# Mixing of blocks 1 to 3 on four row tiles of TensorE, with the banks of latents and gate exchanged for it

## What was changed

Blocks 1 to 3 are mixed with 32x32 matrices straight from `agg`, each on the row tile of TensorE (`tile_position=(g * C, 0)`) that has its 32 partitions: 64 matmuls of 32x128 weights and 32 streamed columns take the place of 16 of 128x128 and 128. Each group of sequences g writes bank g (0 to 3). GpSimd's filling of `mix` falls away. The latents move from banks 0 and 1 to 6 and 4, the gate from 2 to 5, with other waits; VectorE adds the bias once all mixing is done.

```diff
--- before.py
+++ after.py
@@ -60,9 +60,8 @@
 
 
     UP_BANK = [m % WB for m in range(IC)]
-    LAT_BANK = [0, 1]
-    GATE_BANK = 2
-    MIX_BANK = [3, 5, 7, 0]
+    LAT_BANK = [6, 4]
+    GATE_BANK = 5
     MIX0_BANK = [5, 4, 5, 4]
 
     x_v = x.rearrange("(n g) c h -> (g c) n h", g=G)
@@ -117,7 +116,7 @@
         rstd = sb("rstd", [P, 1])
 
 
-        agg = sb("agg", [P, NT, C])
+        agg = sb("agg", [P, 2 * TB, C])
         mix = sb("mix", [P, TB, P])
         agg_b = sb("agg_b", [P, NB * C])
         affine_sb = sb("affine_sb", [P, 2, HID])
@@ -185,6 +184,8 @@
         GATE = ps[:, GATE_BANK, 0:P].rearrange("p (t r) -> p t r", t=TB)
         AGGB_ROWS = ps[0:NB, 2, 0:C]
 
+        MIXED = ps[:, 0:G, :].rearrange("p g (c t r) -> p c g t r", c=HC, t=TB)
+
         Q = [ps[:, 6, :], ps[:, 7, :]]
 
         def shared(t):
@@ -195,7 +196,7 @@
 
         def last_shared(half):
 
-            return [shared(TB - 1), ps[:, LAT_BANK[0], :]][half][:, 0:HID // 2]
+            return [shared(TB - 1), ps[:, 0, :]][half][:, 0:HID // 2]
 
 
         mlp_loaded = sem("mlp_loaded")
@@ -255,7 +256,6 @@
         down_hi_ready = sem("down_hi_ready")
         down_lo_ready = sem("down_lo_ready")
 
-        mix_ready = sem("mix_ready")
         mix_done = sem("mix_done")
         h_ready = sem("h_ready")
         h_kept = sem("h_kept")
@@ -370,16 +370,6 @@
             nc.gpsimd.tensor_tensor(fc1_lo[:, :, :], fc1_raw, fc1_hi[:, :, :].bitcast(fp32),
                                     ALU.subtract).then_inc(fc1_lo_ready, 1)
 
-            def next_mix(b):
-                pool.wait_ge(mix_done, HC * (b + 1))
-                pool.wait_ge(xbeta_ready, b + 1)
-                pool.wait_ge(next_agg_ready, b + 1)
-                for g in range(G):
-                    if g > 0:
-                        pool.wait_ge(mix_ready, G * b + g)
-                    r = slice(g * C, (g + 1) * C)
-                    nc.gpsimd.tensor_copy(mix[r, :, r], agg[r, bass.ds((b + 1) * TB, TB), :]).then_inc(mix_ready, 1)
-
             def x_plus_beta(b):
                 pool.wait_ge(x_loaded, 16 * (b + 1))
                 wait_past(pool, final_done, TB * b)
@@ -397,8 +387,6 @@
             pool.wait_ge(down_lo_ready, 2)
             def pool_block(b):
                 x_plus_beta(b)
-                next_mix(b)
-                pool.wait_ge(mix_ready, G * (b + 1))
                 inverse_deviations(b)
 
             pool_block(0)
@@ -587,9 +575,10 @@
                                         ALU.subtract).then_inc(q_lo_ready, 1)
 
             def mix_bias(b, c):
-                dve.wait_ge(mix_done, HC * b + c + 1)
-                nc.vector.tensor_tensor(h_sum[c], ps[:, MIX_BANK[c], :],
-                                        agg_b[:, bass.ds(b * TOK, TOK)], ALU.add).then_inc(h_ready, 1)
+                dve.wait_ge(mix_done, HC * (b + 1))
+                nc.vector.tensor_tensor(h_sum[c].rearrange("p (t g r) -> p g t r", g=G, r=C), MIXED[:, c, :, :, :],
+                                        agg_b[:, bass.ds(b * TOK, TOK)].rearrange("p (t g r) -> p g t r", g=G, r=C),
+                                        ALU.add).then_inc(h_ready, 1)
 
             def first_mix_low(c):
                 dve.wait_ge(h_hi_ready, c + 1)
@@ -600,8 +589,6 @@
                 if isinstance(b, int) and b == 0:
                     dve.wait_ge(attP_copied, 1)
                     dve.wait_ge(mix0_act, 2)
-                else:
-                    dve.wait_ge(mix_ready, G * b)
                 nc.vector.tensor_tensor(
                     next_terms, weight_T[:, :, :].unsqueeze(1).to_broadcast([P, TB, C, K]),
                     att_P[:, bass.ds((b + 1) * TB, TB), :].unsqueeze(2).to_broadcast([P, TB, C, K]),
@@ -609,7 +596,7 @@
 
             def sum_aggregate(b):
                 dve.wait_ge(next_terms_ready, b + 1)
-                nc.vector.tensor_reduce(agg[:, bass.ds((b + 1) * TB, TB), :], next_terms, AX.X, ALU.add).then_inc(next_agg_ready, 1)
+                nc.vector.tensor_reduce(agg[:, TB:2 * TB, :], next_terms, AX.X, ALU.add).then_inc(next_agg_ready, 1)
 
             def mix_low(b, c):
                 dve.wait_ge(h_hi_ready, HC * b + c + 1)
@@ -723,15 +710,11 @@
                     q_low(m - 4)
             latent_low(0)
             dve.wait_ge(aggb_loaded, 16)
-            mix_bias(1, 0)
-            mix_bias(1, 1)
+            for c in range(HC):
+                mix_bias(1, c)
             top_two(0)
-            mix_low(1, 0)
-            mix_bias(1, 2)
-            mix_low(1, 1)
-            mix_bias(1, 3)
-            mix_low(1, 2)
-            mix_low(1, 3)
+            for c in range(HC):
+                mix_low(1, c)
             for t in range(TB):
                 normalise(0, t)
             with dve.Fori(1, NBLK - 1) as b:
@@ -742,15 +725,11 @@
                     if m == 4:
                         sum_aggregate(b)
                 latent_low(b)
-                mix_bias(b + 1, 0)
-                mix_bias(b + 1, 1)
+                for c in range(HC):
+                    mix_bias(b + 1, c)
                 top_two(b)
-                mix_low(b + 1, 0)
-                mix_bias(b + 1, 2)
-                mix_low(b + 1, 1)
-                mix_bias(b + 1, 3)
-                mix_low(b + 1, 2)
-                mix_low(b + 1, 3)
+                for c in range(HC):
+                    mix_low(b + 1, c)
                 for t in range(TB):
                     normalise(b, t)
             for m in range(IC):
@@ -811,11 +790,17 @@
             fold_expert(0, 1, 1).then_inc(q_done, 1)
             fold_expert(1, 0, 0)
 
-            def mix_chunk(b, c, bank):
-                for t in range(TB):
-                    last = nc.tensor.matmul(ps[:, bank, t * P:(t + 1) * P],
-                                            x_cur[:, t, c * P:(c + 1) * P], mix[:, t, :], start=True, stop=True)
-                last.then_inc(mix_done, 1)
+            def mix_block():
+
+                for c in range(HC):
+                    for t in range(TB):
+                        for g in range(G):
+                            r = slice(g * C, (g + 1) * C)
+                            last = nc.tensor.matmul(MIXED[:, c, g, t, :], x_cur[r, t, c * P:(c + 1) * P],
+                                                    agg[r, TB + t, :], start=True, stop=True,
+                                                    tile_position=(g * C, 0))
+                            if c == HC - 1 and t == TB - 1:
+                                last.then_inc(mix_done, 1)
 
             def first_mix_chunk(c):
                 for t in range(TB):
@@ -884,10 +869,16 @@
                         last = up_chunk(m, c)
                     last.then_inc(up_done, 1)
 
-            def latent_product(b):
+            def latent_product(b, first_block=False):
                 for lc in range(LC):
                     cols = slice(lc * P, (lc + 1) * P)
-                    pe.wait_ge(relu_done, IC * b + WB + lc + 1)
+                    if not first_block:
+                        pe.wait_ge(y_done, TB * b)
+                    elif lc == 0:
+                        pe.wait_ge(q_lo_ready, 1)
+                    else:
+                        pe.wait_ge(h_lo_ready, HC)
+                        pe.wait_ge(h_kept, HC)
                     for c in range(HC):
                         last = three_products(ps[:, LAT_BANK[lc], :], fc1_hi[:, c, cols], fc1_lo[:, c, cols],
                                               h_hi[:, c, :], h_lo[:, c, :], c == 0, c == HC - 1)
@@ -895,7 +886,6 @@
 
             def gate_product(b):
 
-                pe.wait_ge(relu_done, IC * b + WB + LC + 1)
                 pe.wait_ge(h_kept, HC)
                 last = [None] * G
                 for c in range(HC):
@@ -912,8 +902,10 @@
                     rows = slice(t * P, (t + 1) * P)
 
                     wait_past(pe, y_done, TB * b + max(t - 1, 0))
-                    if t == 1 and not last_block:
-                        pe.wait_ge(h_ready, HC * b + 3)
+                    if t == 1:
+                        if first_block:
+                            pe.wait_ge(q_lo_ready, LC)
+                        pe.wait_ge(gate_copied, b + 1)
                     for lc in range(LC):
                         if t == 0:
                             pe.wait_ge(lat_hi_ready, LC * b + lc + 1)
@@ -946,24 +938,14 @@
                     pe.wait_ge(fc1_lo_ready, 1)
                 else:
                     up_product(b)
-                latent_product(b)
+                latent_product(b, first_block)
                 gate_product(b)
                 if not last_block:
 
                     pe.wait_ge(x_loaded, 16 * (b + 2))
-                    pe.wait_ge(mix_ready, G * (b + 1))
+                    pe.wait_ge(next_agg_ready, b + 1)
                     pe.wait_ge(relu_done, IC * (b + 1))
-                    mix_chunk(b + 1, 0, MIX_BANK[0])
-                    if first_block:
```

(10 more changed lines are left out.)

## The computation

```python
agg_w = jnp.einsum('bk,koi->boi', att, weight)          # one 32x32 matrix per sequence
agg_b = att @ bias_k
h = jnp.einsum('boi,bih->boh', agg_w, x) + agg_b[:, :, None]   # the mixing
top = sum of the two largest of (h @ gate_w)            # 8 experts
shared = relu(h @ up_w)**2 @ down_w                     # 512 -> 1024 -> 512
routed = ((h @ fc1_w) @ expert_w * top) @ fc2_w         # 512 -> 256 -> 256 -> 512
out = x + layernorm(shared + routed, gamma, beta)
```

## Where the time went without the edit

| | |
|---|---|
| median of 3 runs | 262.7 us (259.57 to 263.29) |
| time of the profiled execution | 259.19 us |
| its span | 257.4 us |
| mean granted TensorE clock | 0.995 of full speed |
| TensorE matmul busy | 249.4 us, 97% |
| TensorE weight load busy | 208.2 us, 81% |
| VectorE busy | 152.9 us, 59% |
| ScalarE busy | 82.6 us, 32% |
| GpSimd busy | 46.3 us, 18% |
| share of TensorE in the chain that ended last | 93% |

### Its profile

One profiled execution on the slowest core, in us unless ns is written; L12 is line 12 of the kernel. 1 busy time (PEld: TensorE's weight loads), 2 busy tenths in 40 slices (PEclk: granted clock), 3 DMA queues, 4 the chain that ended last, 5 costly groups with the idle time before them and its releaser, 6 DMA issues.

```text
span 257.4 us, 3504 instructions
## 1 busy us (share of the span) xinstructions
PE 249.4 (97%) x1295; PEld 208.2 (81%) x1295; DVE 152.9 (59%) x258; ACT 82.6 (32%) x140; POOL 46.3 (18%) x45
## 2 busy tenths in 40 slices
PE   8899999999999999999999999999999999999991
PEld 7588888888888888888888888888888888788890
DVE  2776599954448984554446984374444953414464
ACT  4684757521113434321111443331111355211110
POOL 1303083001115310001113501001111700001111
PEclk9999999999999999999999999999999999999997
DMA  7996105001111310001100230000111100001111
GB/s 218 357 359 258 68 0 167 1 0 43 41 41 41 118 47 0 3 0 41 42 24 19 80 121 0 0 0 0 41 41 43 41 0 0 3 0 41 41 43 42
DMA packets 9916, 15.60 MB, mean 61 GB/s; under 512 B 944, under 2 KB 4400, under 8 KB 9904
## 3 DMA queue, kind: packets, MB, share of 16 engines
q1 hardware_dynamic: 9600, 15.40, 16.9%
q10 hardware_dynamic: 304, 0.04, 0.1%
HBM read 11.23 MB, written 4.20 MB: 60 GB/s over the span
## 4 chain that ended last, share of the span: by engine, by line
PE 93%; issue 2%; DVE 2%; POOLq 0%; POOL 0%; DVEq 0%
PE ps L837 27%; PE ps L839 27%; PE ps L838 27%; PE ps L816 4%; PE ps L769 2%; PE ps L904 2%; PE ps L822 1%; PE ps L774 1%; DVE relu_sq L571 0%; DVE agg L575 0%; POOLq L78 0%; POOL rstd L393 0%; PE ps L826 0%; DVE stats L666 0%; DVE y_buf L664 0%
## 5 line engine op out<-in xcount | busy, mean ns | idle before, releaser
L838 PE MATMUL ps<-down_lo,sq_hi 128*128 128x512 f32 (+1 forms) x136 | 51.2, 377 | 0.0
L839 PE MATMUL ps<-down_hi,sq_lo 128*128 128x512 f32 (+1 forms) x136 | 51.2, 376 | 0.0
L837 PE MATMUL ps<-down_hi,sq_hi 128*128 128x512 f32 (+1 forms) x136 | 51.2, 376 | 0.0
L837 PE MATMUL ps<-h_hi,up_hi 128*128 128x512 f32 x128 | 50.1, 391 | 0.0
L838 PE MATMUL ps<-h_lo,up_hi 128*128 128x512 f32 x128 | 49.8, 389 | 0.0
L839 PE MATMUL ps<-h_hi,up_lo 128*128 128x512 f32 x128 | 49.8, 389 | 0.0
L393 POOL TENSOR_TENSOR rstd<-mv,half 128x1 f32<-128x1 f32 x16 | 15.7, 984 | 158.9 <-DVE mv L671 153.5
L493 ACT ACTIVATE relu_sq<-ps 128x512 f32<-128x512 f32 x32 | 19.1, 598 | 61.6 <-PE ps L839 48.4
L664 DVE TENSOR_TENSOR y_buf<-ps,y_buf 128x512 f32<-128x512 f32 x15 | 10.4, 692 | 47.7 <-PE ps L839 47.7
L637 DVE CAST sq_hi<-relu_sq 128x512 fp32r<-128x512 f32 x32 | 22.5, 703 | 20.6 <-ACT relu_sq L495 20.0
L510 ACT ACTIVATE y_buf<-ps,top 128x512 f32<-128x512 f32 x16 | 11.0, 689 | 69.8 <-PE ps L839 69.8
(11 more groups left out here) (118 smaller groups left out, 292.5 us busy)
## 6 DMA issues: line engine op xcount, KB each, us to landing
x_cur<-in_x_dram SPq DMA_DIRECT2D x4, 1024.0 KB, 5.3
out_dram<-late SPq DMA_DIRECT2D x15, 256.0 KB, 2.0
late<-in_down_w_dram SPq DMA_DIRECT2D x4, 512.0 KB, 5.1
late<-in_up_w_dram SPq DMA_DIRECT2D x3, 512.0 KB, 9.2
experts_sb<-in_experts_dram SPq DMA_DIRECT2D x1, 768.0 KB, 4.6
agg_b<-aggb_dram SPq DMA_DIRECT2D x1, 768.0 KB, 4.4
latents_sb<-in_latents_dram SPq DMA_DIRECT2D x1, 528.0 KB, 5.1
late<-in_up_w_dram SPq DMA_DIRECT2D x2, 256.0 KB, 6.3
```

The source lines that it names most:

```text
L837: nc.tensor.matmul(dst, a_hi, b_hi, start=first, stop=False)
L838: nc.tensor.matmul(dst, a_hi, b_lo, start=False, stop=False)
L839: return nc.tensor.matmul(dst, a_lo, b_hi, start=False, stop=last)
```

## On the chip

The kernel now needs 3.9% more time.

| | before | after |
|---|---|---|
| median of 10 runs | 262.81 us (258.92 to 263.29) | 270.61 us (267.88 to 273.86) |
| profiled execution | 259.19 us | 270.39 us |
| its span | 257.4 us | 268.6 us |
| its mean granted TensorE clock | 0.995 | 0.983 |
| TensorE matmul busy | 249.4 us | 258.3 us |

The change made the kernel slower, ratio 1.0388 with a 95% interval of 1.0323 to 1.0453; it leaves out executions over 1.5% above the fastest of their kernel, some of those of before, which is why it exceeds the quotient of the medians, 1.030. Over twelve executions of after the mean clock was 0.966 to 0.983, six of them at 0.966; over eight of before 0.993 to 0.997. The profiled execution of after, at 0.983, is thus one of those whose clock fell least.

The account below looks back on a forecast made before the run. The prediction took TensorE, busy 97% of the span, to bound the kernel. To 262.7 us it added 3.75 us for the wait in block 0 and 0.6 us for three mixings, giving 267.1 us, range 263 to 285 us.

Parts of the forecast that it names:

- Mixing stays about as long, 3.8 us, because four row tiles load their weights side by side: Mixing on TensorE in three blocks: overlapping weight loads give 3.8 us against 3.59 us, +0.2 us each, +0.6 us.
- The exchanged banks cost 3.75 us in block 0: Latent product in block 0: waits for bank 6, holding the folded expert, from 39.85 to 43.60 us, +3.75 us.
- Nothing else costs time; the sum is the wait and the mixing, 267.1 us: Whole kernel: only the block 0 wait, +3.75 us, and the mixing, +0.6 us, are added to 262.7 us.
- The strongest way to a clear slowdown is that weight loads go one after another, 299 us: Mixing: loads of different row tiles don't overlap, 14.3 us, +10.7 us a block, +32 us in all, about 299 us.
- The chances, nearly even between no change and slower: Whole kernel: faster by over 2% 0.04, within 2% 0.46, slower by over 2% 0.50.
- The later bias additions and new waits cost nothing: Later blocks: new waits were met long before; bias additions after all mixing have the down product's 26 us.
- GpSimd's copies: Filling of `mix` on GpSimd: the copies it loses ended no wait of TensorE, so nothing is gained.

## Review

### Why the prediction was wrong

The measured cause first. 267.1 us was forecast and 270.6 us measured, against 262.8 us before. The change costs time in two ways, and saves none. Moving the latents to banks 6 and 4 makes TensorE wait 3.44 us in block 0 for VectorE to take the folded expert out of bank 6, and its clock then falls to half speed for 3.4 us of the latent product. With that exchange of banks alone the kernel took 267.2 us beside 261.7 us. Mixing on 32-row tiles in one stretch of 3.7 us makes the clock fall to half speed at the end of some of the mixings, 1.5 us each, though TensorE never waits there. With row tiles kept and the wait taken out it took 266.8 us; with the mixing also cut in two pieces it took 263.6 us. In the profile of the changed kernel the stretch with the wait is 3.58 us longer, the half clock costs 3.26 us and the longer mixing 0.36 us, together 7.2 us of the 7.8 us between the medians. The medians can't be taken apart more finely than that: the ten runs of the kernel before alone lie between 258.9 and 263.3 us.

- *Mixing stays about as long, 3.8 us, because four row tiles load their weights side by side.* Right in size, 3.71 us at full clock against 3.59 us before, 128 passes at 29 ns, and right in that the loads overlap. The "TensorEngine Tiling (Array Packing)" page of the Trainium skill, section "Tiling Modes", says that different tiles can load weights and multiply in parallel; this trace agrees, as its 128 loads, one after the other at the 112 ns of a full mixing pass, would have taken 14.3 us. The page "TensorE: Matmul & The Clock Gate" of the Trainium skill, section "LDWEIGHTS (loading the stationary operand)", says that a 32x128 weight load takes as long as a 128x128 one; the trace agrees, 187 ns against 192 ns in the record. That the loads set the pace of 29 ns is not shown: the gate matmuls, with loads of 8 columns only, have passes 28 ns apart, so it may as well be a shortest distance between passes that doesn't depend on the load.
- *The exchanged banks cost 3.75 us in block 0.* Right in place, cause and nearly in size: 3.58 us between the two profiles, 3.94 us with the exchange alone.
- *Nothing else costs time; the sum is the wait and the mixing, 267.1 us.* This is the step that failed: it took every matmul behind the wait and behind the mixing at full clock, a term put at nothing. The half clock cost 3.26 us in the profile of the changed kernel, nearly the 3.5 us by which the forecast was short. Of that, 1.73 us lay in block 0 (2.86 us with the exchange of banks alone) and 1.53 us at the mixing of block 3; with the wait taken out it came at two mixings of three. Over twelve executions of the changed kernel the mean clock was 0.966 to 0.983, against 0.993 to 0.997 for the kernel before. The profiled one, 0.983, was a mild one: at 0.966, as six of the twelve had it, an estimate from the mean clocks is about 7.8 us lost by the falls instead of 3.3 us. The wait was priced as idle time and not as a cause of slow time after it, and the narrow matmuls by their duration alone.
- *The strongest way to a clear slowdown is that weight loads go one after another, 299 us.* It didn't come about. The wait and the mixing alone, 3.9 us in the profiles, are 1.5%; what made the slowdown clear was the clock, which the prediction had not named.
- *The chances, nearly even between no change and slower.* They leaned the right way, but the 0.46 on a time within 2% rested on the missing term. That 270.6 us lies within the stated 263 to 285 us is luck: the upper part of that range was meant for loads that overlap only partly, and not for the clock.
- *The later bias additions and new waits cost nothing.* Right: besides that in block 0, TensorE's only wait is one of 1.2 us at the very start, which the kernel before has too. (The down product with the routed part lasts 27.3 us in the profile before, not 26.)

GpSimd's copies of 5.6 us in all (46.3 to 40.7 us busy) were saved, where nothing waited for them.

What stays open: whether the clock answers to the few streamed columns, the 32 rows or the gate matmuls ahead of them, and why it fell at some mixings and not at others; no run varied these alone. Only the length of the stretch was varied, by one cut in the middle. Nor is it shown what makes the start of the program 3.9 us longer in some executions, or that the change has no part in it.

### What to carry to other kernels

When TensorE bounds a kernel, price a new idle gap of a few microseconds at more than its length (3.4 us cost 1.7 us more here, 3.8 us cost 2.9 us more), and look at the granted clock behind it. A busy row doesn't protect the clock: if small tiled matmuls must be used, spread them between full ones and weigh what each cut costs, here 0.35 us a block against 1.55 us for a fall. Before a result is moved to another bank, look up when that bank's last reader is done in the first round too, where the schedule differs from the loop's. And take executions with the same start-up, or leave the start-up out, before two profiles are subtracted.

### What the runs showed of the hardware

- TensorE's clock fell to 0.50 of full speed with matmul records at 100% busy: at 113.0 us at the end of an unbroken mixing on 32-row tiles in the kernel with the wait taken out. In the same kernel with the mixing in two halves it stayed at 90% or more in every fortieth of the span (mean 0.999).
- It doesn't fall every time: at one mixing of three in the profile of the changed kernel, two of three in the kernel with the wait taken out. A full-array mixing of the same length (3.59 us) was not followed by it in either trace that has it, six mixings in all.
- A wait of 3.44 us was followed by 3.4 us at half clock in one execution, beginning 0.7 us after its end. In another the clock fell within a wait of 3.77 us, and 5.8 us of matmuls behind it ran at half clock.
- Identical TensorE instructions at the start of the program ran at half pace up to about 5.5 us in one execution and about 17 us in another, which moved the first up matmul from 14.83 to 18.70 us. The granted clock in the trace shows 1.00 there in both.
- Four row tiles with 128-column loads ran side by side at 29 ns a pass, against 112 ns for a pass of the whole array with loads of the same 128 columns: nearly the same total, 3.71 and 3.59 us, as there are four times as many passes.
